# Self-attention: denominators and values in two successive steps, masks behind the scores on diagonal blocks only, variances copied out by DVE

### What is the reference?

```python
q1, q2, k1, k2 = ...                       # 16 heads of 16
v = heads(v_w, 32)
att1 = softmax(where(causal, q1 @ k1.T * 0.25, -inf))
att2 = softmax(where(causal, q2 @ k2.T * 0.25, -inf))
y = (att1 - lam * att2) @ v                # (B, 16, 256, 32)
y = (y - mean(y)) / sqrt(var(y) + 1e-5)    # over the 32 of a head
x = x + (y * (1 - LAMBDA_INIT)).reshape(B, T, 512) @ c_w
```

### Which lines change?

Denominators are computed in the step where both were computed before, values one step later; ScalarE's squares, GpSimd's product and sum and DVE's terms follow. For the maxima, the masks are added behind the score matmuls in place of ahead of them, and only to the diagonal blocks, which for 8 of 12 pairs of banks is half of the columns (`mask_q` has half the columns). The variances go from step 3 to step 4, and DVE copies them out of PSUM, from where ScalarE takes the root; the output projection goes from step 7 to step 9. In the tail ScalarE's and DVE's work on batch 2's output stands ahead of the root of batch 3. Left out below: the declarations, and a semaphore that is merged into another.

```diff
@@ -837,13 +837,23 @@
     return [("T", b)] + [("QK", 4 * b + i) for i in range(4)] + [("V", 2 * b + t) for t in range(2)]
 
 
-def values_at(b, n):
+def dens_at(b, n):
 
     if n % 3 != 1:
         return None
     if n >= 4:
         return b, (n - 4) // 3
     return (b - 1, NG - 1) if b > 0 else None
+
+
+def values_at(b, n):
+
+    return dens_at(b, n - 1) if n % 3 == 2 else None
+
+
+def squares_at(b, n):
+
+    return dens_at(b, n - 2) if n % 3 == 0 and n > 0 else (b - 1, NG - 2) if n == 0 and b > 0 else None
 
 
 def pieces_between(b, k):
...
@@ -873,13 +883,13 @@
         for n in range(NEXP):
             if max_pair_at(b, n):
                 pair(then, *max_pair_at(b, n))
-            if n == 9 and b + 1 < B:
-                then.append(("N", b + 1))
-            if b > 0 and n == 3:
+            if b > 0 and n == 4:
                 then.append(("R", b - 1))
             if b > 0 and n == 5:
                 then.extend([("S", 2 * b - 2), ("S", 2 * b - 1)])
-            if b > 0 and n == 7:
+            if n == 9 and b + 1 < B:
+                then.append(("N", b + 1))
+            if b > 0 and n == 9:
                 then.append(("C", b - 1))
     then += [("R", B - 1), ("S", 2 * B - 2), ("S", 2 * B - 1), ("C", B - 1)]
     return first, then
...
@@ -1107,12 +1118,15 @@
                 pool.affine_select(out=v, in_=v, compare_op=ALU.is_ge, fill=0.0, base=0,
                                    pattern=[[0, v.shape[1]], [1, P]], channel_multiplier=-1).then_inc(masked, 1)
 
-            def combine(b, g):
+            def multiply_dens(b, g):
                 k = NG * b + g
                 pool.wait_ge(den_read, k + 1)
                 if k > 0:
                     pool.wait_ge(squared, 2 * k)
                 pool.tensor_mul(den2[:], dens[:, 0, :], dens[:, 1, :]).then_inc(den2_done, 1)
+
+            def combine(b, g):
+                k = NG * b + g
                 pool.wait_ge(y_read, 2 * k + 2)
                 if g == 0 and b > 0:
                     pool.wait_ge(s_read, 2 * b)
...
@@ -1121,8 +1135,11 @@
             for b in range(B):
                 for n in range(NEXP):
                     mask_prob(b, n)
+                    if dens_at(b, n):
+                        multiply_dens(*dens_at(b, n))
                     if values_at(b, n):
                         combine(*values_at(b, n))
+            multiply_dens(B - 1, NG - 1)
             combine(B - 1, NG - 1)
 
         @block.tensor
...
@@ -1195,20 +1212,20 @@
                 if n == 0:
                     pe.wait_ge(loaded[b % STACKS], 16 * (12 if b < STACKS else 28))
                 bank = [free_slot(("M", 24 * b + 2 * n + j)) for j in range(2)]
-                for s in range(2):
-                    for j in range(2):
-                        rows = slice(64 * j, 64 * j + 64)
-                        tri = mask_q[rows, s, P * (1 - qh):2 * P]
-                        pe.matmul(bank[j].rearrange("p (n k) -> p n k", n=np_), ident_q[rows, s, :],
-                                  tri.unsqueeze(1).broadcast_to([64, np_, P * (qh + 1)]), start=(s == 0), stop=False)
                 nk = P * (qh + 1)
                 st = stack[b % STACKS]
                 for p in range(np_):
                     for j in range(2):
                         rows = slice(64 * j, 64 * j + 64)
-                        mm = pe.matmul(bank[j][:, p * nk:(p + 1) * nk], st[m][rows, p0 + p, qh * P:(qh + 1) * P],
-                                       st[2 + m][rows, p0 + p, 0:nk], start=False, stop=(p == np_ - 1))
-                        if p == np_ - 1:
+                        pe.matmul(bank[j][:, p * nk:(p + 1) * nk], st[m][rows, p0 + p, qh * P:(qh + 1) * P],
+                                  st[2 + m][rows, p0 + p, 0:nk], start=(p == 0), stop=False)
+                for s in range(2):
+                    for j in range(2):
+                        rows = slice(64 * j, 64 * j + 64)
+                        diagonal = bank[j].rearrange("p (n k) -> p n k", n=np_)[:, :, nk - P:nk]
+                        mm = pe.matmul(diagonal, ident_q[rows, s, :], mask_q[rows, s, :].unsqueeze(1).broadcast_to([64, np_, P]),
+                                       start=False, stop=(s == 1))
+                        if s == 1:
                             mm.then_inc(m_ready, 1)
 
             def turn_max(b):
...
@@ -1238,28 +1255,31 @@
                                            start=True, stop=True)
                 mm.then_inc(scored, 1)
 
-            def weigh(b, g):
-
-                pe.wait_ge(masked, NEXP * b + 3 * g + 3)
-                if g == 0:
-                    pe.wait_ge(v_read, 2 * b + 2)
-                if NG * b + g > 0:
-                    pe.wait_ge(den_read, NG * b + g)
-                    pe.wait_ge(y_read, 2 * (NG * b + g))
+            def weigh(b, g, ones):
+
+                out = dn if ones else y
+                if ones:
+                    pe.wait_ge(masked, NEXP * b + 3 * g + 3)
+                    if NG * b + g > 0:
+                        pe.wait_ge(den_read, NG * b + g)
+                else:
+                    if g == 0:
+                        pe.wait_ge(v_read, 2 * b + 2)
+                    if NG * b + g > 0:
+                        pe.wait_ge(y_read, 2 * (NG * b + g))
                 a = [prob[(3 * g + k) % 6] for k in range(3)]
-                for out, ones in ((dn, True), (y, False)):
-                    for m in range(2):
-                        for kb in range(2):
-                            for hl in range(4):
-                                j, pl, h = hl % 2, hl // 2, 4 * g + hl
-                                rows = slice(32 * hl, 32 * hl + 32)
-                                lhs = ones32[:] if ones else val[b][:, kb, VD * h:VD * (h + 1)]
-                                if kb == 0:
-                                    mm = pe.matmul(out[rows, m, :], lhs, a[m][:, j, pl * NQ:(pl + 1) * NQ], start=True, stop=False)
-                                else:
-                                    mm = pe.matmul(out[rows, m, P:NQ], lhs, a[2][:, j, (2 * m + pl) * P:(2 * m + pl + 1) * P],
-                                                   start=False, stop=True)
-                    mm.then_inc(y_ready, 1)
+                for m in range(2):
+                    for kb in range(2):
+                        for hl in range(4):
+                            j, pl, h = hl % 2, hl // 2, 4 * g + hl
+                            rows = slice(32 * hl, 32 * hl + 32)
+                            lhs = ones32[:] if ones else val[b][:, kb, VD * h:VD * (h + 1)]
+                            if kb == 0:
+                                mm = pe.matmul(out[rows, m, :], lhs, a[m][:, j, pl * NQ:(pl + 1) * NQ], start=True, stop=False)
+                            else:
+                                mm = pe.matmul(out[rows, m, P:NQ], lhs, a[2][:, j, (2 * m + pl) * P:(2 * m + pl + 1) * P],
+                                               start=False, stop=True)
+                mm.then_inc(y_ready, 1)
 
             def variances(b):
                 bank = free_slot(("R", b))
...
@@ -1310,18 +1330,21 @@
                     if max_pair_at(b, n):
                         max_pair(*max_pair_at(b, n))
                     scores(b, n)
-                    if n == 9 and b + 1 < B:
-                        turn_max(b + 1)
+                    if b > 0 and n == 4:
+                        variances(b - 1)
+                    if dens_at(b, n):
+                        weigh(*dens_at(b, n), True)
                     if values_at(b, n):
-                        weigh(*values_at(b, n))
-                    if b > 0 and n == 3:
-                        variances(b - 1)
+                        weigh(*values_at(b, n), False)
                     if b > 0 and n == 5:
                         spread(b - 1, 0)
                         spread(b - 1, 1)
-                    if b > 0 and n == 7:
+                    if n == 9 and b + 1 < B:
+                        turn_max(b + 1)
+                    if b > 0 and n == 9:
                         project_out(b - 1)
-            weigh(B - 1, NG - 1)
+            weigh(B - 1, NG - 1, True)
+            weigh(B - 1, NG - 1, False)
             variances(B - 1)
             spread(B - 1, 0)
             spread(B - 1, 1)
...
@@ -1381,10 +1404,8 @@
                 act.activation(z_sq[:, g, :], z[:, g, :], ACT.Square).then_inc(squared, 1)
 
             def roots(b):
-                act.wait_ge(r_ready, b + 1)
-                if b > 0:
-                    act.wait_ge(rstd_done, b)
-                act.activation(std[:], banks[BANK["R", b]][:, 0:NQ], ACT.Sqrt).then_inc(r_read, 1)
+                act.wait_ge(r_read, b + 1)
+                act.activation(std[:], std[:], ACT.Sqrt).then_inc(rooted, 1)
 
             def x_roots(b):
                 act.wait_ge(x_var, b + 1)
...
@@ -1415,18 +1436,19 @@
                     exp(b, n)
                     if n == 9 and b + 1 < B:
```

(40 more changed lines are left out.)

### What does the profiler show before the change?

How to read it: one execution, slowest core, us unless ns; L and a number is a source line. 1 busy time by engine, 2 the same in 40 slices (tenths; PEclk the granted TensorE clock), 3 DMA queues, 4 the chain that set the end, 5 groups by cost and what they waited for, 6 DMA issues and landing times. The chain is left out here.

```text
span 1557.4 us, 38540 instructions
## 1 busy us (share of the span) xinstructions
PE 1405.0 (90%) x16207; PEld 867.7 (56%) x16207; DVE 1024.1 (66%) x1753; ACT 849.7 (55%) x1146; POOL 351.3 (23%) x497
## 2 busy tenths in 40 slices
PE   4999999999999999999999999488777749999997
PEld 2445555555555555555555554244555428888887
DVE  4677777776777776777776990374554236676665
ACT  2347777766777766777766779123546323323331
POOL 5213333100333000333000000611334342232200
PEclk8999999999999999999999999698999869999999
DMA  7846554422555432555331210375200054222200
GB/s 277 283 130 204 180 185 163 151 94 84 164 170 176 129 112 82 162 173 172 114 112 56 67 37 2 125 255 184 86 10 17 21 186 142 69 81 68 68 1 27
DMA packets 83993, 187.58 MB, mean 120 GB/s; under 512 B 10264, under 2 KB 39800, under 8 KB 81784
## 3 DMA queue, kind: packets, MB, share of 16 engines
q1 hardware_dynamic: 69528, 141.09, 27.0%
q10 hardware_dynamic: 11424, 38.80, 8.0%
q0 software_dynamic: 2880, 5.38, 1.4%
HBM read 136.70 MB, written 47.97 MB: 119 GB/s over the span
## 5 line engine op out<-in xcount | busy, mean ns | idle before, releaser
L767 DVE TENSOR_REDUCE max_parts<-ring 128x1 f32<-128x512 f32 x1024 | 645.9, 685 | 219.9 <-PE ring L534 218.0
L691 ACT ACTIVATE prob<-score 128x1024 f32<-128x1024 f32 x512 | 521.0, 1024 | 126.2 <-PE score L576 125.7
L589 PE MATMUL low<-prob,val 128*17 128x256 f32 x4096 | 320.5, 385 | 0.3 <-ACT head_out L685 0.2
L534 PE MATMUL ring<-stack,qs 64*128 64x512 f32 x1024 | 282.1, 495 | 20.3 <-DVE max_parts L767 11.0
L534 PEld LDWEIGHTS ring<-stack,qs 64*128 64x128 f32 x1024 | 112.7, 183 | 233.5 <-DVE max_parts L767 136.0
L576 PE MATMUL score<-qs,stack 64*128 64x256 f32 x2048 | 229.8, 283 | 0.2 <-ACT prob L691 0.2
L576 PEld LDWEIGHTS score<-qs,stack 64*128 64x128 f32 x2048 | 212.6, 185 | 28.5 <-ACT prob L691 14.7
L314 POOL CAST k_part<-k_full 128x256 fp32r<-128x256 f32 x134 | 53.3, 398 | 363.3 <-ACT k_full L657 318.7
L498 PE MATMUL ring<-ctxr,weights 128*32 128x256 f32 x1792 | 117.1, 379 | 0.0
L589 PEld LDWEIGHTS low<-prob,val 128*17 128x17 f32 x4096 | 68.1, 95 | 70.5 <-ACT prob L691 0.6
L316 POOL TENSOR_TENSOR k_part<-k_full,k_part 128x256 fp32r<-128x256 f32 x134 | 98.2, 733 | 10.8
(11 more groups left out here) (225 smaller groups left out, 1905.9 us busy)
## 6 DMA issues: line engine op xcount, KB each, us to landing
stack<-k_parts SPq DMA_DIRECT2D x192, 256.0 KB
ctxr<-in_ctx ACTq DMA_DIRECT2D x72, 512.0 KB, 3.6
k_parts<-k_part SPq DMA_DIRECT2D x64, 512.0 KB, 4.1
e_w<-in_L_ffn_W SPq DMA_DIRECT2D x16, 1024.0 KB, 7.4
s_stack<-attn_parts SPq DMA_DIRECT2D x48, 256.0 KB, 4.1
attn_parts<-s_stage SPq DMA_DIRECT2D x16, 256.0 KB, 3.4
attn_parts<-s_prob SPq DMA_DIRECT2D x16, 256.0 KB, 3.8
qs<-q_parts SPq DMA_DIRECT2D x36, 64.0 KB
```

What stands on the lines that cost most here:

```text
L534: pe.matmul(bank[:], qs[64 * j:64 * j + ROWS, V % QU, pair, qh * P:(qh + 1) * P], stack[V % 2][64 * j:64 * j + ROWS, pair, chunk * 512:(ch ...
L589: mm = pe.matmul(acc[32 * hq:32 * hq + DH + 1, :], val[U // QU % 2][:, kt, 4 * (U % QU) + hq, :], prob[s % 4][:, hq % 2, hq // 2, :], star ...
L691: act.activation(prob[s % 4][:], score[s % 2][:], ACT.Exp).then_inc(exp_done, 1)
L767: dve.tensor_reduce(max_parts[:, 4 * j + 2 * pair + qh, chunk:chunk + 1], ring[SLOT["max", m] % RING][:], AX.X, ALU.max).then_inc(max_read, 1)
```

### How long did it take before?

| | us |
|---|---|
| median of 3 runs (1555.98 to 1563.89) | 1560.51 |
| the profiled execution's own time | 1559.11 |
| its span in the profile | 1557.4 |
| PE busy over the span | 1405.0 (90%) |
| DVE busy | 1024.1 (66%) |
| ACT busy | 849.7 (55%) |
| POOL busy | 351.3 (23%) |

### What happened to the run time?

The edit saved 1.3% of the run time.

The changed kernel takes 1540.63 us (median of four runs, 1539.11 to 1544.17) against 1561.24 us for the kernel before in the same comparison: a ratio of 0.9873, interval 0.9846 to 0.99, or 20.6 us less. Its profiled execution took 1540.61 us and spans 1538.9 us, 18.5 us less than the 1557.4 us before.

The account below looks back on a forecast made before the run. DVE and TensorE were taken to wait for each other in turn in the self-attention loop, lengthened by 2.7 us of denominators and values. Terms: 18 + 1 - 1 - 3 - 1 = 14 us gained, so 1546 us, range 1538 to 1555.

Parts of the forecast that it names:

- the sum: Whole kernel: 18 + 1 - 1 - 3 - 1 = 14 us gained; faster by over 0.5% was given 0.83.
- the steps with maxima: Self-attention loop, 32 steps: three steps fall from 8.5 to 6.8 us, 10.7 x 1.7 = 18 us gained.
- the last batch: Batch without maxima: three steps take 5.7 us with a 1.1 us wait, near ScalarE's own work; nothing gained.
- the losses set aside: Given back: about 1 us net for moved variances, 3 us for the maxima's load, 1 us in the tail.
- the split: Steps with maxima: TensorE's 2.7 us become two halves of about 1.35 us, each hidden behind 1.29 us of reductions.
- The masks' 0.2 us per pair: Self-attention loop: 0.2 us less in the eight of twelve pairs whose mask columns halve.
- The first phase: Phase that is nearly all TensorE: shorter masks give 1 us more.
- the load of the negated maxima behind a residual's store: Load that waited 1.1 us already now queues behind a store two steps later: 3 us lost.
- TensorE's two waits for the root: Step 3, ahead of the masks: the 1.3 us wait for the square root goes.
- the new in-order wait: DVE held by the root; with the maxima's load, some 8 us in each of three batches; slower kernel 0.04.
- The tail: End of the stage: the last copy adds 1 us.

### Why was the prediction right, and which of its terms were off?

Forecast were 1546 us, in a range of 1538 to 1555, and a faster kernel; measured were 1540.6 us, against 1561.2 before, a gain of 20.6 us where the sum had 14. The cause was forecast rightly. That the sum came out as near as it did is in part luck, because its errors point both ways: the steps with maxima gave some 5 us less than forecast, while the last batch gave 9.0 us where none were forecast, and the losses set aside were smaller.

**The main cause is the split, as forecast.** In a step with maxima DVE reduces for 1.29 us, and TensorE must wait for that before it can fill the banks again. Denominators and values in one go held TensorE for 2.7 us, so that DVE stood idle. In halves of 1.43 us each, this work runs beside a reduction and outlasts it by little. With the values put back beside the denominators and all else of the change kept, the kernel took 1560.06 us, 0.9999 of the kernel before (0.9975 to 1.0024); with the split alone it took 1541.49 us, a ratio of 0.987. The waits of the kernel before in this stage (us in all, times, longest) shrink accordingly:

```profile
ACT s_prob L1364 <- PE s_score L1237: 59.7, 33, 6.5
...
DVE s_neg_max L1463 <- PE s_ring L1209: 32.4, 23, 2.7
...
PE s_ring L1202 <- DVE s_neg_max L1463: 17.4, 16, 1.2
...
PE s_dn L1258 <- POOL s_prob L1107: 6.1, 5, 2.3
```

to these of the changed kernel:

```profile
ACT s_prob L1387 <- PE s_score L1254: 44.4, 36, 5.3
DVE s_neg_max L1485 <- PE s_ring L1226: 27.4, 24, 2.9
...
PE s_ring L1220 <- DVE s_neg_max L1485: 12.2, 10, 1.3
```

**The last batch was the step that failed.** The forecast gave it no gain, since three of its steps took 5.7 us, less a wait of 1.1 us, which looked near ScalarE's own work. ScalarE copies the denominators of each group of four heads out of PSUM, 16 times in the loop; the stretch from the twelfth of these copies to the last, all in the last batch, fell by 9.0 us, from 33.76 to 24.80. It holds four groups, and ScalarE was busy for only 17.56 us in it, 4.4 us a group. The whole batch had been judged by one group of 5.7 us; the next four, which share TensorE with the variances and the 3.64 us of projection and ran at a granted clock of 0.86, took 8.4, 7.8, 9.7 and 7.9 us from copy to copy, and 6.5, 6.8, 7.2 and 4.4 us in the changed kernel. With the values beside the denominators in that batch alone the stretch was 29.07 us: 4.3 us are the split, which lets the next scores, and so the exponentials and the diagonal mask, run under the values. The other part goes with the moved work: with the split alone the stretch was 27.71 us, 2.9 more than with the whole change, and with all but the split 29.56 us, 4.2 less than before. So the split is worth 4.3 to 6.1 us of the 9.0 and the moved work 2.9 to 4.2, by what stands already; no run says which of the moved pieces it is.

**The steps with maxima were forecast too well.** The forecast had three steps, one cycle of the loop, fall from 8.5 to 6.8 us, 1.7 us less. The 8.5 us began with a step whose masks were not to be halved; the same three steps took 8.36 us before and 7.14 after, 1.22 us less. Of that 0.98 us are the split (8.12 us with the values put back) and 0.23 to 0.24 the shorter masks (7.37 us with the masks ahead and on all columns again). The forecast's own lengths of 2.3, 2.2 and 2.5 us make 7.0 without the masks, where 7.37 was measured: behind denominators and values TensorE never waits, so that its own work sets the length, and the two steps took 2.45 and 2.61 us. This is the term's larger error. The masks' 0.2 us per pair was too much as well: in the three steps they gave 0.02 us where TensorE waits for DVE and 0.1 us in each of the two steps where it doesn't. The sum was not consistent here either, for 24 of the 32 steps have halved masks, and 0.2 us in each would have left 6.55 us and not 6.8. At 1.22 us, the 10.7 cycles with maxima make 13 us in place of 18, which is an estimate from one cycle; the whole stretch with maxima gave 12.4.

The first phase was forecast to gain 1 us from the shorter masks and gained 0.7 us in its part with maxima, 30.5 to 29.8 us, in every trace with short masks. In the medians the masks don't show: with the masks of before put back into the changed kernel it took 1539.3 us and the stage 0.2 us more; with these masks alone on the kernel before it was 1558.93 us, ratio 1.0003 (0.9982 to 1.0024).

**What was given back was less than feared.** For the load of the negated maxima behind a residual's store 3 us were set aside. The timeline of the changed kernel at the start of the last batch has one wait, 0.2 us above the 1.11 before:

```profile
1184.79 0.74 PE L1254 MATMUL s_score<-s_stack 64*128 64x256 f32 x8 [1.32 <-DMA s_stack<-s_neg_rows]
```

The 3.66 us of projection, which now stand between the maxima's turning and those scores, may have covered the rest; no run tests that. TensorE's two waits for the root in the kernel before, of 1.3 us each, are gone, as forecast. For the root, read in step 4 of batch 1:

```profile
1120.88 1.28 ACT L1408 ACT_TABLE_LOAD   x1
...
1121.46 0.42 DVE L1509 COPY s_std<-s_ring 128x256 f32<-128x256 f32 x1 [0.59 <-PE s_ring L1289]
...
1122.18 0.42 ACT L1408 ACTIVATE s_std<-s_std 128x256 f32<-128x256 f32 x1
...
1122.63 1.75 DVE L1515 RECIPROCAL s_rstd<-s_std 128x256 f32<-128x256 f32 x1 [0.74 <-ACT s_std L1408]
```

The copy lies under ScalarE's table load, so it costs nothing at this place: the reciprocal starts 1.75 us behind the load's start, and with the root read straight from PSUM it was 1.71 us (1118.68 to 1120.39). DVE is held for 2.9 us (1121.46 to 1124.38), during which TensorE has the denominators to do, so that the new in-order wait is partly covered. The Trainium skill, page "ScalarE: Activation LUTs", section "What ACT_TABLE_LOAD costs", puts a load at about 1283 ns, which these 1.28 us bear out, and a drain of about 1380 ns on top of it; here the root starts 0.02 us behind the load, so that no such drain is seen. The tail lost 0.6 us between the traces where 1 us was forecast, and the copy's own part there is 0.9 us: with the root read from PSUM, table load to reciprocal took 2.39 us in place of 3.29.

**Part of the gain came by way of the clock.** The forecast did not count it. In the batches with maxima, from the first copy of denominators to the twelfth, TensorE's granted clock was 0.95 before and 0.98 after; from the twelfth to the last it was 0.86 and 1.00. These are averages between its two levels: 1.00 is 2.4 GHz throughout, 0.50 is 1.2. In the batches with maxima it was 0.98 in all five kernels with the split, and 0.95, 0.95 and 0.91 in the three without. How much the clock gave can be bounded by the time for which TensorE is busy with the same matmuls (the same but for two to four of some 1790 at the cuts). With the masks of before put back into the changed kernel, it was busy for 81.83 + 22.04 = 103.87 us in the two stretches, against 83.25 + 26.40 = 109.65 in the kernel before: 5.8 us less. With the values put back in the changed kernel it was 86.29 + 23.12 = 109.41 us, against 80.31 + 22.04 = 102.35 with the split: 7.1 us less. So 6 to 7 us of the some 20 are an estimate of the most that the clock gave. The Trainium skill, page "TensorE: Matmul & The Clock Gate", section "What's actually happening", says that the gate is set "based on how busy the PE has been recently"; that agrees with the traces: fewer and shorter waits, and a higher clock. No run here holds the clock fixed, so the split's gain by waits and by clock is not divided further.

### What carries over to other kernels?

When two engines hand banks to each other in turn, look at each step for work that belongs to neither hand: a piece about as long as the other engine's turn hides beside it (1.43 us beside 1.29 us here), one twice as long lengthens the step by its second half (3.75 us in place of some 2.3). Cut such a piece to the length of the wait before shortening anything else; halved columns of a small matmul were worth 0.02 us in a step where TensorE waited anyway and 0.1 us where it didn't. And judge a stretch by its whole length over the number of its parts, not by one part that went well.

### What did the runs show that was not expected?

- The kernel with DVE's copy of the variances taken out again was faster than the changed one, 0.9819 of the kernel before against 0.9873. The stage accounts for 2.0 us of the 8, of which 0.9 in the tail are shown to be the copy's; the rest lies in places with the same code or within what single stretches differ by.
- The next stage, the same code in all kernels, lasted 300.3 us in three of the traces and 302.9 to 303.9 in the others, and the first copy of denominators came between 1088.2 and 1096.1 us. Spans of single traces therefore differ by some 10 us for reasons outside the stage, and only the stretches inside it could be compared to a microsecond.
- The table load ahead of the root took 1.28 us, with 0.02 us between its end and the root.
- The masks' effect on the first phase, 0.7 us, shows in the traces and is lost in the medians, whose ratio is known only to 0.2%.
